# Twelve late fields instead of eight in the last two tiles of a DLRM tower, with the smaller gram held in PSUM whole

### What is the reference?

```python
e = jnp.stack([tbl_0[ids[:, 0]], ..., tbl_49[ids[:, 49]]], axis=1)      # 512 x 50 x 16
gram = jnp.einsum('bid,bjd->bij', e, e)
z = gram[:, _I_IDX, _J_IDX]                                             # i < j: 512 x 1225
h = jnp.concatenate([z, dense_ctx], axis=1)                             # 512 x 1241
h = jnp.maximum(h @ W_top1 + b_top1, 0.0)                               # 512 x 512
h = jnp.maximum(h @ W_top2 + b_top2, 0.0)                               # 512 x 256
y = h @ W_top3                                                          # 512 x 1
```

### What does the change do?

In tiles 2 and 3 the late fields are 12 instead of 8, so the gram there has 38 fields instead of 42. All of its 128 samples are held in PSUM at once: 13 samples of each half fit into each of the four gram banks, the other 3 go to the two banks of the lookup. ACT alone copies it, in six instructions per half, where ACT and DVE had four each in each of two rounds; in tile 1 ACT copies the second round alone. The slots of z are packed anew: 5 for the gram and 6 for late pairs of fields instead of 7 and 4, 11 as before, with 8 moves per tile instead of 9 and none from POOL. DVE starts the late dots of tile 2 after the first round of copies of tile 1. PE's and ACT's lists are put into another order.

```diff
-LATE = 8
+LATE = 12
 EARLY = FIELDS - LATE
 EARLY_BIG = EARLY - NS
 DOTS_FROM = 2
-CHUNKS = [(0, 8), (8, 14), (14, 16)]
+CHUNKS = [(0, 6), (6, 10), (10, 12)]
+LATE_CHUNKS = [(12, 20), (20, 24)]
+
+
+
+HALF = QUAD // HALVES
+FIT = 512 // EARLY
+OVER = HALF - FIT
...
-LATE_SLOT = 7
-LATE_ROWS = FIELDS - 1
-MOVES = [(98, 13, 7, 4, 0, 10), (111, 9, 7, 3, 0, 7),
-         (0, 32, 0, 7, 0, 35), (32, 9, 0, 7, 32, 35), (41, 32, 0, 7, 0, 28), (73, 2, 0, 7, 32, 28),
-         (75, 27, 0, 7, 0, 21), (102, 20, 0, 7, 0, 14), (122, 6, 0, 7, 0, 0)]
-DENSE_AT, DENSE_SLOT = 111, 10
-SLOT_ROWS = [128] * 7 + [120] * 3 + [127]
-
-
-MOVERS = [(9, 0, 0), (5, 4, 0), (5, 4, 0), (4, 2, 3)]
+LATE_SLOT = 5
+LATE_AT = FIELDS - 2
+LATE_ROWS = LATE_AT + FIELDS - 1
+MOVES = [(97, 18, 5, 6, 0, 12), (0, 32, 0, 5, 0, 33), (37, 32, 0, 5, 0, 28), (69, 27, 0, 5, 0, 23),
+         (96, 22, 0, 5, 0, 18), (115, 11, 5, 6, 0, 6), (32, 5, 0, 5, 32, 33), (118, 5, 0, 5, 0, 1)]
+DENSE_AT, DENSE_ROWS, DENSE_SLOTS = 123, 4, 4
+SLOT_ROWS = [127] * 4 + [123] + [126] * 6
+
+
+MOVERS = [(8, 0), (3, 5), (5, 3), (5, 3)]
...
-        OUTS_ACT = [OUTS] + [OUTS // 2] * (TILES - 1)
-        OUTS_DVE = [OUTS - n for n in OUTS_ACT]
+        OUTS_ACT = [(8, 8), (4, 8), (6, 6), (6, 6)]
+        OUTS_DVE = [(0, 0), (4, 0), (0, 0), (0, 0)]
...
+        def filled_early(q, half):
+            return ps_gram[q][64 * half:64 * half + EARLY, 0:FIT * EARLY].rearrange("i (n j) -> i j n", n=FIT)
+
+        def samples_early(q, half):
+            at = QUAD * q + HALF * half
+            return gram[0:EARLY, 0:EARLY, at:at + FIT]
+
+        def filled_over(b, half):
+            return ps_look[b][64 * half:64 * half + EARLY, 0:2 * OVER * EARLY].rearrange(
+                "i (q n j) -> i j q n", q=2, n=OVER)
+
+        def samples_over(b, half):
+            at = HALF * half + FIT
+            return gram[0:EARLY, 0:EARLY, :].rearrange("i j (q s) -> i j q s", q=QUADS)[:, :, b::2, at:at + OVER]
...
-            pool.wait_ge(layer1, 4 * (LAST - 1))
-            pool.wait_ge(gram_out_act, act_outs(LAST, ROUNDS))
-            pool.wait_ge(gram_out_dve, dve_outs(LAST, ROUNDS))
-            for m in MOVES[MOVERS[LAST][0] + MOVERS[LAST][1]:]:
-                move(pool, z_in_pool, LAST, *m)
...
-                for q in range(OUTS_ACT[t] // HALVES):
-                    for half in range(HALVES):
-                        act.activation(samples(t, r, q, half), filled(t, q, half), ACT.Copy).then_inc(gram_out_act, 1)
+                if t < DOTS_FROM:
+                    for q in range(OUTS_ACT[t][r] // HALVES):
+                        for half in range(HALVES):
+                            act.activation(samples(r, q, half), filled(q, half), ACT.Copy).then_inc(gram_out_act, 1)
+                else:
+                    for q in range(QUADS):
+                        act.activation(samples_early(q, r), filled_early(q, r), ACT.Copy).then_inc(gram_out_act, 1)
+                    for b in range(2):
+                        act.activation(samples_over(b, r), filled_over(b, r), ACT.Copy).then_inc(gram_out_act, 1)
...
             moves(1)
             relu1(0)
             gram_out(2, 0)
+            gram_out(2, 1)
             relu2(0)
-            gram_out(2, 1)
             moves(2)
             copy_y(0)
+            for s in range(PAIRS_LATE):
+                late_to_z(2, s)
             relu1(1)
             relu2(1)
+            gram_out(LAST, 0)
             copy_y(1)
-            late_to_z(2)
-            gram_out(3, 0)
-            gram_out(3, 1)
-            moves(3)
+            gram_out(LAST, 1)
+            moves(LAST)
+            late_to_z(LAST, 0)
+            late_to_z(LAST, 1)
             relu1(2)
+            late_to_z(LAST, 2)
             relu2(2)
+            late_to_z(LAST, 3)
             copy_y(2)
-            late_to_z(3)
-            relu1(3)
-            relu2(3)
-            copy_y(3)
+            late_to_z(LAST, 4)
+            late_to_z(LAST, 5)
+            relu1(LAST)
+            relu2(LAST)
+            copy_y(LAST)
...
-            def dots_and_gram_out(t):
-                late_dots(t, 0)
-                gram_out(t, 0)
-                late_dots(t, 1)
-                gram_out(t, 1)
-                for k in range(2, LATE):
-                    late_dots(t, k)
 
...
             gram_out(1, 0)
-            gram_out(1, 1)
+            turn(2)
+            for k in range(LATE):
+                late_dots(2, k)
             turn_small(3)
-            turn(2)
-            dots_and_gram_out(2)
-            turn(3)
-            dots_and_gram_out(3)
+            turn(LAST)
+            for k in range(LATE):
+                late_dots(LAST, k)
             dve.wait_ge(vec_in, 16)
             last_relu1()
             last_relu2()
...
+            def rows_turned(t):
+                pe.wait_ge(turned_small, t + 1)
+                pe.wait_ge(turned, len(CHUNKS) * (t + 1))
+                if t < DOTS_FROM:
+                    pe.wait_ge(turned_late, len(LATE_CHUNKS) * (t + 1))
+
+            def copied(t, r):
+                pe.wait_ge(gram_out_act, act_outs(t, r))
+                if dve_outs(t, r):
+                    pe.wait_ge(gram_out_dve, dve_outs(t, r))
...
+            def gram_early(t):
+                rows_turned(t)
+                copied(t, 0)
+                pe.wait_ge(pairs_ok, len(GROUPS) * TILES)
+                if t > DOTS_FROM:
+                    pe.wait_ge(late_z, PAIRS_LATE * (t - DOTS_FROM))
+
+                def one(half, q, n, bank, at):
+                    e = emb_t[QUAD * q:QUAD * q + DIM, t % 2, HALF * half + n, 0:EARLY]
+                    return pe.matmul(bank[64 * half:64 * half + EARLY, at * EARLY:(at + 1) * EARLY],
+                                     lhsT=e, rhs=e, start=True, stop=True)
+
+                for half in range(HALVES):
+                    for n in range(OVER):
+                        for q in (0, 1):
+                            last = one(half, q, FIT + n, ps_look[q], n)
+                    last.then_inc(over_ok, 1)
+                    for n in range(FIT):
+                        for q in range(QUADS):
+                            one(half, q, n, ps_gram[q], n)
+                    pe.wait_ge(over_ok, HALVES * (t - DOTS_FROM) + half + 1)
+                    for n in range(OVER):
+                        for q in (2, 3):
+                            last = one(half, q, FIT + n, ps_look[q - 2], OVER + n)
+                    last.then_inc(gram_ok, 1)
...
             gram_round(1, 0)
             first(0, [0])
             gram_round(1, 1)
-            first(0, [1, 2, 3])
-
-            gram_round(2, 0)
+            first(0, [1, 2])
+            gram_early(2)
+            first(0, [3])
             second(0)
-            gram_round(2, 1)
+            first(1, [0, 1])
+            flip(2, 0)
             third(0)
-            first(1)
+            flip(2, 1)
+            first(1, [2])
+            flip(2, 2)
+            flip(2, 3)
+            first(1, [3])
+            flip(2, 4)
+            flip(2, 5)
             second(1)
+            first(2, [0])
+
+            gram_early(LAST)
             third(1)
-            for s in range(PAIRS_LATE):
-                flip(2, s)
-            first(2, [0, 1])
-
-            gram_round(LAST, 0)
-            first(2, [2])
-            gram_round(LAST, 1)
+            first(2, [1, 2])
+            flip(LAST, 0)
             first(2, [3])
-            flip(LAST, 0)
+            flip(LAST, 1)
             second(2)
-            third(2)
-            flip(LAST, 1)
-            pe.wait_ge(gram_out_act, act_outs(LAST, ROUNDS))
-            pe.wait_ge(gram_out_dve, dve_outs(LAST, ROUNDS))
+            copied(LAST, ROUNDS)
             moved(LAST)
 
             def early_slots(c):
@@ -697,15 +747,18 @@
                         done.then_inc(layer1, 1)
 
             early_slots(0)
+            flip(LAST, 2)
             early_slots(1)
+            third(2)
             early_slots(2)
-            flip(LAST, 2)
+            flip(LAST, 3)
             early_slots(3)
-            late_slot(0)
-            late_slot(1)
-            flip(LAST, 3)
-            late_slot(2)
-            late_slot(3)
+            for s in range(4):
+                late_slot(s)
+            flip(LAST, 4)
+            late_slot(4)
+            flip(LAST, 5)
+            late_slot(5)
             second(LAST)
             third(LAST)
```

More of the change, by code:

```diff
@@ L107, in dlrm_tower @@
         emb_t = sb("emb_t", [P, 2, QUAD, FIELDS], f32)
-        prod = sb("prod", [P, 2, LATE_ROWS, DIM], f32)
-        dots = sb("dots", [P, 2, LATE // 2, 2, LATE_ROWS], f32)
+        prod = sb("prod", [P, 2, FIELDS - 1, DIM], f32)
+        dots = sb("dots", [P, 2, LATE // 2, LATE_ROWS], f32)
         gram = sb("gram", [FIELDS, FIELDS, P], f32)
@@ L152, in dlrm_tower @@
         PAIRS_LATE = LATE // 2
-        OUTS = QUADS * HALVES
-        OUTS_ACT = [OUTS] + [OUTS // 2] * (TILES - 1)
-        OUTS_DVE = [OUTS - n for n in OUTS_ACT]
```

(72 more changed lines are left out.)

18 lines of the change are left out of this document (6 added, 12 removed).

### What does the profiler show before the change?

One profiled execution on the slowest core, in us unless ns is written; L12 is line 12 of the kernel. 1 busy time (PEld: TensorE's weight loads), 2 busy tenths in 40 slices (PEclk: granted clock), 3 DMA queues, 4 the chain that ended last, 5 costly groups with the idle time before them and its releaser, 6 DMA issues.

```text
span 155.2 us, 4501 instructions
## 1 busy us (share of the span) xinstructions
PE 106.0 (68%) x1936; PEld 98.2 (63%) x1936; DVE 116.1 (75%) x254; ACT 37.3 (24%) x87; POOL 97.5 (63%) x106
## 2 busy tenths in 40 slices
PE   0000865097419990975499999599956999389993
PEld 0000844096219980953498998499945999379992
DVE  6499999999996989999550871899962349999010
ACT  0896000000005564000050503540033044211021
POOL 3787777777777777777777777787777770400000
PEclk9999999758955696599557999959999999869999
DMA  4959999500100001431011153015001000510000
GB/s 100 362 169 343 386 389 388 215 6 7 12 6 11 6 13 13 96 91 17 8 6 12 11 115 84 11 14 126 13 9 11 6 11 6 105 24 4 0 0 1
DMA packets 7709, 12.44 MB, mean 80 GB/s; under 512 B 2655, under 2 KB 5715, under 8 KB 7562
## 3 DMA queue, kind: packets, MB, share of 16 engines
q1 hardware_dynamic: 3403, 8.68, 16.4%
q0 software_dynamic: 3168, 0.98, 6.3%
q10 hardware_dynamic: 1119, 2.50, 5.2%
HBM read 9.73 MB, written 0.03 MB: 63 GB/s over the span
## 4 chain that ended last, share of the span: by engine, by line
PE 43%; DVE 35%; issue 6%; ACT 5%; SPq 3%; ACTq 3%; DMA 2%; DVEq 0%
PE ps_h L601 17%; DVE onehot L403 16%; PE ps_gram L575 9%; DVE pairs L414 7%; PE ps_gram L601 6%; PE ps_h L617 5%; PE ps_look L554 4%; DVE gram L467 2%; SPq L191 2%; DVE tbl L386 2%; DMA z<-gram 2%; DVE tbl L391 2%; DVE emb_t L446 2%; ACTq L282 2%; PE ps_h L647 2%
## 5 line engine op out<-in xcount | busy, mean ns | idle before, releaser
L258 POOL DMA_INDIRECT emb_b<-in_tbl,ids x96 | 95.3, 993 | 31.0 <-issue 28.9
L554 PE MATMUL ps_look<-tbl,onehot 128*128 128x96 bf16 x472 | 33.3, 239 | 30.1 <-DVE onehot L403 29.5
L554 PEld LDWEIGHTS ps_look<-tbl,onehot 128*128 128x128 bf16 x472 | 29.3, 117 | 33.9 <-DVE tbl L391 16.1
L302 ACT ACTIVATE gram<-ps_gram 50x400 f32<-50x400 f32 (+1 forms) x40 | 19.1, 477 | 74.6 <-PE ps_gram L575 71.4
L601 PE MATMUL ps_h<-z,w 128*128 128x128 f32 (+2 forms) x264 | 34.8, 297 | 0.6 <-ACT z L316 0.6
L403 DVE TENSOR_SCALAR onehot<-id_all,iota_f 128x512 bf16<-128x512 f16 (+1 forms) x108 | 33.8, 376 | 0.6 <-PE ps_look L554 0.6
L601 PEld LDWEIGHTS ps_h<-z,w 128*128 128x128 f32 (+2 forms) x264 | 33.6, 211 | 1.0 <-issue 0.7
L467 DVE COPY gram<-ps_gram 42x336 f32<-42x336 f32 (+1 forms) x24 | 12.6, 527 | 17.3 <-PE ps_gram L575 12.4
L575 PE MATMUL ps_gram<-emb_t 16*50 16x50 f32 (+1 forms) x1024 | 15.6, 236 | 10.5 <-DVE emb_t L446 8.5
L575 PEld LDWEIGHTS ps_gram<-emb_t 16*50 16x50 f32 (+1 forms) x1024 | 13.5, 132 | 12.6 <-issue 9.3
L483 DVE TENSOR_REDUCE dots<-prod 128x42 f32<-128x672 f32 (+7 forms) x16 | 14.6, 911 | 0.5
(11 more groups left out here) (34 smaller groups left out, 40.2 us busy)
## 6 DMA issues: line engine op xcount, KB each, us to landing
id_all<-id_scratch SPq DMA_DIRECT2D x4, 832.0 KB, 11.1
w<-in_w_slots SPq DMA_DIRECT2D x1, 2816.0 KB
emb_b<-in_tbl,ids POOLq DMA_INDIRECT x96, 2.4
tbl<-in_small_tbl ACTq DMA_DIRECT2D x2, 400.0 KB, 4.2
z<-gram SPq DMA_DIRECT2D x7, 112.0 KB
tbl<-in_small_tbl ACTq DMA_DIRECT2D x3, 256.0 KB, 5.8
w<-in_W_top SPq DMA_DIRECT2D x1, 512.0 KB
z<-gram SPq DMA_DIRECT2D x4, 98.0 KB
```

Of the source, the lines that this page charges most:

```text
L258: pool.indirect_dma_start(out=emb_b[:, t % 2, k, 0:DIM], out_offset=None, in_=a[f"tbl_{BIG[k]}"], in_offset=bass.IndirectOffsetOnAxis(ap=i ...
L302: act.activation(samples(t, r, q, half), filled(t, q, half), ACT.Copy).then_inc(gram_out_act, 1)
L554: last = pe.matmul(ps_look[n % 2][:, 2 * PARTS * k:2 * PARTS * (k + 1)], lhsT=onehot[:, c % OH_RING, k, :], rhs=tbl3[:, at:at + 2, :, :].r ...
```

### What were the times without the change?

| | before |
|---|---|
| median of 3 runs | 156.91 us (156.82 to 156.97) |
| the profiled execution | 156.97 us |
| its span in the trace | 155.2 us |
| PE busy | 106.0 us (68%) |
| DVE busy | 116.1 us (75%) |
| ACT busy | 37.3 us (24%) |
| POOL busy | 97.5 us (63%) |
| PE busy from 85 to 155.2 us | 59.64 of 70.20 us |
| granted TensorE clock, 100 to 105 us | 0.66 |
| granted TensorE clock, 105 to 135 us | 1.00 (0.98 in the last 5 us) |
| granted TensorE clock, 135 to 140 us | 0.68 |
| granted TensorE clock, 140 to 155.2 us | 1.00 |

### Did it help?

Change in run time: +3.2%.

| | before | changed |
|---|---|---|
| median of 12 runs | 156.86 us (154.70 to 159.31) | 161.19 us (160.55 to 164.0) |
| span of the profiled execution | 155.2 us | 159.2 us |
| PE busy | 106.0 us | 110.7 us |

The changed kernel is slower: the ratio of the changed kernel to the one before is 1.032, with a 95% interval of 1.028 to 1.036.

What follows compares the result with a forecast made beforehand. TensorE was taken to bound the kernel from about 77 us; shorter waits less exposed flips and a hand-over put layer 2 of tile 3 near 147 instead of 150.0 us, likeliest gain 2.4: 154.5 us, range 152.4 to 156.7.

Steps and rivals of the forecast that it cites:

- The gram keeps 256 matmuls per tile, a little narrower: TensorE's gram in tiles 2 and 3: count of records unchanged, matmuls slightly narrower; no cost given for its new place.
- one dip at 1.6 us: TensorE's granted clock: the sum assumed no dip; a single dip would give back 1.6 us of the gain.
- the way to a slower kernel, 158.3 us: Three hand-overs of 1.3 to 1.7 us each lower the clock, 1.6 us each; ScalarE's list delays a relu; slower 0.10.
- The sum of 147 us for layer 2 of tile 3: Without any clock dip, layer 2 of tile 3 comes at about 147 us instead of 150.0.
- The 1.85 us wait in front of the second gram round of tile 2: TensorE's wait before tile 2's second gram round should go, as layer-1 chunks cover ScalarE's copies; 1.85 us.
- the 2.36 us before layer 2 of tile 2: TensorE's wait there shrinks by about 1 us, since relu 1 no longer stands behind copies and moves.
- The instructions behind it: 16 TensorE instructions after the 2.36 us wait: 3.59 us instead of 2.02, a lower clock costing 1.57 us.
- Tile 3's early rows: Four gathers less, so turned about 5 us earlier than 118.67; gram issued ahead of most of tile 2's layer 1.
- the last dot: VectorE, with four more dots and eight gram copies less per tile, ends its last dot near 137 us, off the path.
- ScalarE's copies: Gram copies on ScalarE alone: an estimated 0.6 us each, some 6 us per tile, covered by layer-1 chunks.
- the hand-over before layer 2 of tile 0: TensorE's hand-over before the second layer of tile 0 becomes exposed, costing about 1.3 us.
- the last two flips: Two flips at the end stand directly before the slot that needs them, costing 0.6 us each.

### Why was the prediction wrong?

The prediction was 154.5 us, between 152.4 and 156.7; the kernel took 161.19 us.

The main cause of the slowdown: the whole gram of tile 2, 128 small matmuls in one run, was put where SyncE and ScalarE issue the moves of tile 1 (the DMAs that spread its grams over z), and there TensorE was starved of work: 8.4 us for what took 3.7 us before, +4.7 us. Holding the moves back until the gram was done cut it to 5.4 us, leaving them out cut it to 5.8 us, while keeping them as many but tiny left 7.2 us. About 1.1 us of what remained without the moves is a single gap in a run of this length. A second cost is the clock: it fell during this gram, so the layer-1 chunk behind it took 5.0 instead of 2.6 us, and again at the end of tile 3's gram, where a gap of 1.0 us and 2.0 us on two chunks came on top. With nothing changed but a layer-1 chunk put between the two halves of each gram, the kernel took 157.4 us instead of 161.2, level with the kernel before, which took 157.9 us beside it (154.0 to 164.0).

Step by step:

- "The gram keeps 256 matmuls per tile, a little narrower", and the sum had no term for its cost in the new place: this is the step that failed. The count held, the cost did not: 8.4 us instead of 3.7 in tile 2, and 4.1 instead of 3.1 in tile 3, with a gap of 0.98 us behind it. In the kernel before, rounds of 1.3 to 2.1 us stood between layer work and, in tile 2, after ScalarE had issued its share of the moves. The new order put twice as many in one run and inside the issuing on both engines. With halves and with the moves held back they took 1.92 and 2.02 us again.
- The clock: one dip at 1.6 us was counted, and the way to a slower kernel, 158.3 us, was that each hand-over brings one and that a relu comes late. Two dips came, but neither behind a hand-over: at the waits of 1.38, 1.55 and 1.49 us the clock stayed at or went back to 1.00, and the relus cost no more than these waits. They came in and behind the two grams, and cost 2.4 us, and 2.0 plus 0.4 us. The kernel before had two as well, of about 1.2 and 1.6 us, so some 2.0 us of the slowdown are the clock's. In tile 3 the clock fell while TensorE was recorded busy, so busy time alone did not keep it up.
- The sum of 147 us for layer 2 of tile 3, 3.0 us less than before: the gains it names (1.85, about 1 and 1.57 us) less the costs it names (1.3 us and twice 0.6) are 1.9 us. It comes out only with a second dip that the kernel before had, at 100.7 us behind its gram round, worth about 1.2 us (11.48 us instead of 10.3 for layer 1 of tile 1), which the prediction does not name. Measured was 154.1 us.
- The 1.85 us wait in front of the second gram round of tile 2 went, as foreseen, and the 2.36 us before layer 2 of tile 2 became 1.49 (a gain of 0.9 us, about 1 foreseen). The instructions behind it ran at full clock, 2.02 instead of 3.59 us. These gains were real: the last stage is 1.1 us shorter.
- Tile 3's early rows are turned 4.9 us earlier (5 foreseen), the last dot ends at 135.9 us (137 foreseen), off the path.
- ScalarE's copies take 5.35 us per tile (6 foreseen); the hand-over before layer 2 of tile 0 is 1.38 us (1.3 foreseen); each of the last two flips costs 0.64 us, a flip of 0.27 and a wait of 0.37 (0.6 foreseen).

With each gram in halves around a layer-1 chunk, the gains of the change and what is left of its loss in tile 2 cancel: 64.8 us against 64.7 before, from the first chunk behind tile 1's gram to layer 2 of tile 3. What is left of the loss is 3.6 us of gaps and 2.4 us of slow clock: so much these two parts shrank when the moves of tile 1 were held back as well, in a kernel that took 158.5 us because it paid for it elsewhere, with 6.35 us of waiting for relu 1 of tile 0.

Not shown: what in the issuing of DMAs on two other engines holds TensorE back, and whether one of the two would do alone; SyncE's alone, beside a round of half the length in the kernel before, did not. It is also not shown why the clock falls in such a run. The scattered gaps and the single gap of 1.0 to 1.6 us in a long run are told apart by what makes them go away; for the single gap the traces also hold a match in time with the packets that bring instructions, told below, but no run changes these packets.

### What carries over to other kernels?

A run of tiny matmuls is not worth what it costs elsewhere in the same trace: read it from a place with the same neighbours, and look at what the other engines issue at that time. Keep such runs short and put large matmuls between them; here that one edit of the order was worth 3.8 us between the medians and 5.3 us in the traces. What an earlier transpose or a wait taken away gives back can be lost again if the order that it allows merges two such runs or moves one into a burst of DMA issues.

### What did the runs show of the hardware?

- While SyncE and ScalarE issued ten DMAs, runs of 16x38 matmuls came at 8 to 24 records per microsecond in the changed kernel, where 16x42 matmuls came at 94 before, with gaps of 0.2 to 0.5 us that no semaphore explains. The gaps began 1.3 to 1.9 us behind the first issue in all four kernels that had both together, also with DMAs of 512 bytes, and were absent in the three kernels where tile 2's gram had no issues, or a single one just ahead, beside it. They were absent too in the kernel before, where SyncE alone issued three DMAs (92.09 to 94.40 us) beside a run of 128 records (92.86 to 94.91 us). Layer work, at some 12 records per microsecond, shows no such gaps there while both engines issue (88.1 to 91.2 us).
- A whole gram of 256 records in one run met one gap of 0.98 to 1.60 us right behind it, in every one of the four kernels that had it in tile 3; where tile 2's gram was in one run and no moves were issued, the gap came after 182 records and took 1.11 and 1.16 us. In halves without issues beside them there was none. The Trainium skill, "Runtime: NRT & Kernel Launch", section Instruction fetch mechanics, says that an engine's instructions come in blocks of 16 KiB over a DMA queue of the engine's own, and that this is mostly hidden. The page of the profile shows such a queue, 15 packets and 0.25 MB in all, and the packed traces have the time of each packet. In all six cases the gap ended 1.3 to 1.5 us after one of them had come in: in tile 3 the packets were in at 126.49 (changed kernel), 126.94 (tiny moves), 126.64 (moves held back) and 124.69 us (no moves) and the gaps over at 127.83, 128.41, 127.92 and 126.09 us; in tile 2, with the moves held back and without them, at 93.28 and 92.42 us against 94.62 and 93.77 us. So a wait for instructions fits, and would then not be hidden in such a run; it is a match in time, as no run changes the fetching alone. The scattered gaps have no such match: in the changed kernel they began at 90.39 us, before the packet of 90.88 to 92.22 us had started.
- The granted clock fell in tile 3 at 126.2 us although TensorE was recorded as busy nearly without a break since 118.4 us, lately with small matmuls only. It also fell inside this gram with the moves held back (125.5 us) and without moves (123.6 us), and behind the gap that followed it with tiny moves (128.8 us); in all three kernels with a layer-1 chunk between the halves it stayed at 1.00.
